# First stage of a cross-attention megakernel: one folded layer norm, keys and context keys by halves, first queries normalised from PSUM, values behind them, loads issued in the order of use

**Profiler page.** The page is one execution under the profiler, slowest core; times in us unless marked ns, Lnnn a source line. Parts: engine busy times, 40 slices in busy tenths (PEclk is TensorE's granted clock), DMA queues, the critical chain, the costliest instruction groups (busy, mean ns, idle before and its releaser), DMA issues.

```text
span 207.2 us, 3620 instructions; the slowest of 8 cores (199.7 to 207.2 us)
## 1 busy us (share of the span) xinstructions
PE 174.1 (84%) x1128; PEld 149.1 (72%) x1128; DVE 139.6 (67%) x523; ACT 120.1 (58%) x364; POOL 64.6 (31%) x96
## 2 busy tenths in 40 slices
PE   4620999989999999889989897976499999998771
PEld 4610288869989999779869786856399986787660
DVE  0455276959997678998886562499866846486571
ACT  2018109975899986879779875862245462542310
POOL 5480054463456240605251000399400201000500
PEclk9975799999999999999999999999679999999997
DMA  3899999982799600000000000000000000000001
GB/s 59 236 219 334 282 267 206 177 223 108 230 311 286 188 3 0 2 3 0 2 0 3 2 0 3 0 0 0 2 0 3 0 0 5 0 0 3 0 2 51
DMA packets 7753, 16.63 MB, mean 80 GB/s; under 512 B 3309, under 2 KB 4918, under 8 KB 7222
## 3 DMA queue, kind: packets, MB, share of 16 engines
q0 software_dynamic: 1840, 8.39, 16.0%
q1 hardware_dynamic: 5894, 8.01, 14.0%
HBM read 18.23 MB, written 0.26 MB: 89 GB/s over the span
## 4 chain that ended last, share of the span: by engine, by line
PE 48%; DVE 21%; ACT 10%; DMA 7%; POOL 5%; issue 4%; SPq 2%; DVEq 0%; ACTq 0%
DMA a_w_kvx<-in_w_kvx 7%; PE ps L650 6%; PE ps L1665 5%; PE ps L773 5%; PE ps L1680 4%; PE ps L746 3%; PE ps L57 3%; PE ps L657 2%; ACT a_p L341 2%; PE ps L760 2%; PE ps L774 2%; PE ps L732 2%; ACT a_y L360 2%; PE ps L1709 2%; PE ps L1724 2%
## 5 line engine op out<-in xcount | busy, mean ns | idle before, releaser
L57 PE MATMUL ps<-ident 128*128 128x128 f32 x178 | 24.3, 290 | 2.8 <-POOL ident L245 2.8
L57 PEld LDWEIGHTS ps<-ident 128*128 128x128 f32 x178 | 23.0, 205 | 4.2 <-POOL ident L245 2.8
L224 POOL TENSOR_TENSOR a_q_rstd<-a_q_var,minus_half 128x8 f32<-128x8 f32 x8 | 13.4, 1677 | 36.2 <-DVE a_q_var L483 36.2
L341 ACT ACTIVATE a_p<-ps,a_top 128x256 f32<-128x256 f32 x32 | 15.2, 475 | 11.1 <-DVE a_top L558 11.0
L746 PE MATMUL ps<-work 128*128 128x256 f32 x64 | 20.3, 399 | 0.3
L773 PE MATMUL ps<-a_pT,work 128*128 128x256 f32 x64 | 17.7, 399 | 3.2 <-ACT a_pxT L352 3.0
L1665 PE MATMUL ps<-w_q,xs_parts 128*128 128x256 f32 x100 | 18.5, 313 | 1.4 <-issue 1.4
L237 POOL TENSOR_SCALAR work<-work,a_q_rstd,a_q_shift 128x128 f32<-128x128 f32 x32 | 16.1, 513 | 8.0 <-DVE a_q_shift L541 8.0
L650 PE MATMUL ps<-w_q,xs_parts 128*128 128x256 f32 x128 | 17.6, 290 | 0.0
L1069 POOL TENSOR_TENSOR late_rstd<-late_mv,minus_half 128x1 f32<-128x1 f32 x6 | 3.4, 571 | 43.4 <-DVE late_mv L1336 43.4
L1665 PEld LDWEIGHTS ps<-w_q,xs_parts 128*128 128x128 f32 x100 | 14.9, 207 | 2.7 <-issue 1.8
(11 more groups left out here) (232 smaller groups left out, 435.4 us busy)
## 6 DMA issues: line engine op xcount, KB each, us to landing
w_q<-in_w_q POOLq DMA_DIRECT2D x8, 512.0 KB, 23.3
late_up<-in_up SPq DMA_DIRECT2D x1, 2304.0 KB, 11.8
a_w_kv<-in_w_kv POOLq DMA_DIRECT2D x2, 1024.0 KB, 15.6
a_w_kvx<-in_w_kvx SPq DMA_DIRECT2D x2, 1024.0 KB, 18.8
a_w_out<-in_w_out POOLq DMA_DIRECT2D x1, 2048.0 KB, 34.9
late_down<-in_down SPq DMA_DIRECT2D x1, 1152.0 KB, 14.1
late_w_kv<-in_a_wkv SPq DMA_DIRECT2D x1, 512.0 KB
x<-in_x SPq DMA_DIRECT2D x1, 256.0 KB, 3.9
```

What stands on the lines that cost most here:

```text
L57: nc.tensor.matmul(bank[:, 0:128], ident[:], ident[:], start=True, stop=True)
L224: nc.gpsimd.tensor_tensor(out, var, minus_half[0:rows, 0:columns], ALU.pow).then_inc(ready, 1)
L341: nc.scalar.activation(p[:, s, t], ps_s[:, t, 0:S], ACT.Exp, bias=top[:, s, t, 0:1], accum_out=total[:, s, t, 0:1])
```

**Timings so far.**

| what | value |
|---|---|
| median of three runs | 209.29 us (208.67 to 210.11) |
| the profiled execution: own time | 208.94 us |
| its span, slowest core | 207.2 us |
| TensorE busy | 174.1 us (84%) |
| VectorE busy | 139.6 us (67%) |
| ScalarE busy | 120.1 us (58%) |
| GpSimd busy | 64.6 us (31%) |
| granted TensorE clock, mean of the slowest core | 0.952 |

**Reference program.**

```python
ln_out = _ln(hidden_states, ln_w, ln_b)
q = _fp8_linear_pertensor(ln_out, wq, wq_scale, q_in_scale).reshape(b, s, g, hpg, d)
q = _ln(q, qln_w, qln_b)
k = _ln(_fp8_linear_pertensor(ln_out, wk, wk_scale, k_in_scale).reshape(b, s, g, d), kln_w, kln_b)
v = _fp8_linear_pertensor(ln_out, wv, wv_scale, v_in_scale).reshape(b, s, g, d)
core = _gqa(q, k, v).reshape(b, s, nh * d)
qx = _ln(_fp8_linear_pertensor(ln_out, wqx, wqx_scale, qx_in_scale).reshape(b, s, g, hpg, d), qxln_w, qxln_b)
kx, vx = jnp.split(jnp.einsum('bsi,oi->bso', cond, w_kv_x), 2, axis=-1)
kx = _ln(kx.reshape(b, sc, g, d), kxln_w, kxln_b)
xout = _gqa(qx, kx, vx.reshape(b, sc, g, d)).reshape(b, s, nh * d)
catq = _div_clamp_fp8(jnp.concatenate([core, xout], axis=-1), proj_smooth)
return jnp.einsum('bsi,oi->bso', catq, wproj) * (proj_in_scale * proj_w_scale)
```

**Modification.**

- The two norms of x become one: the row is scaled by (var·(1+eps)+eps²)^-1/2, and the second pass of statistics, power and normalising goes.
- SyncE loads the context and the context keys' weights, each by halves, ahead of three small parameter loads; the context values' weights are issued only once the context keys' have landed. GpSimd loads the keys' weights by halves, the values' weights once the first half has landed, and the rest of the queries' weights later.
- Context keys of both halves go to one bank, half c on partitions 64c to 64c+63, so statistics, power, normalising and transposes run over 128 rows and half the columns.
- Keys are made, normalised and turned by halves of four groups; the queries of group 0 are read from PSUM instead of from a copy; values and context values come later, behind them.
- The steps start at -2 instead of -6. The filling products of TensorE are 4, 6 and 6 instead of 6 and 8 (besides the first 18).

```diff
-    STEPS = range(-6, NH + 4)
+    STEPS = range(-2, NH + 4)
-    K_BANKS, V_BANKS, CK_BANKS, CV_BANKS = (2, 3, 6, 7), (6, 7, 6, 7), (4, 5), (5, 4)
+    K_BANKS, CK_BANK, V_BANKS = ((2, 3), (6, 7)), 4, (5, 4)
...
-        for dst, src in ((vin[:], P["vin"].rearrange("(t p) n -> p t n", p=128)),
-                         (sca[:], P["sca"].partition_broadcast(128)), (vec[:], P["vec"]),
+        sp.dma_start(vin[:], P["vin"].rearrange("(t p) n -> p t n", p=128)).then_inc(vin_in, 16)
+        for half in range(2):
+            sp.dma_start(ctxT[:, :, half], P["ctxT"].rearrange("(t p) n -> p t n", p=128)).then_inc(ctx_in, 16)
+            cols = slice(half * CHUNK, (half + 1) * CHUNK)
+            sp.dma_start(w_kvx[:, :, cols], P["w_kvx"].rearrange("(t p) n -> p t n", p=128)[:, :, cols]
+                         ).then_inc(w_kx_in, 16)
+        for dst, src in ((sca[:], P["sca"].partition_broadcast(128)), (vec[:], P["vec"]),
                          (inv_smooth[:], P["smooth"])):
             sp.dma_start(dst, src).then_inc(params_in, 16)
...
+        sp.wait_ge(w_kx_in, 32)
+        sp.dma_start(w_kvx[:, :, NG:], P["w_kvx"].rearrange("(t p) n -> p t n", p=128)[:, :, NG:]
+                     ).then_inc(w_vx_in, 16)
...
-        keys_in(0, w_k_in)
+        keys_in(0, w_k0_in)
...
+        keys_in(1, w_k1_in)
         queries_in(0)
         pool.wait_ge(consts_ready, 2)
+        power(mv[:, :, 1], rstd[:], x_var_ready, 1, x_rstd_ready)
         nc.gpsimd.memset(pxT[:], 0.0).then_inc(blocks_zeroed, 1)
-        for i in range(2):
-            power(mv[:, :, 1], rstd[:], x_var_ready, i + 1, x_rstd_ready)
+        pool.wait_ge(w_k0_in, 16)
+        values_in()
         queries_in(1)
-        keys_in(1, w_v_in)
...
+        queries_in(2)
+        power(kx_var[:], kx_rstd[:], kx_var_ready, 1, kx_rstd_ready)
+        keys_power(0)
+        queries_power(0)
+        queries_in(3)
+        output_in()
+        keys_power(1)
+        for g in range(4, G):
             queries_in(g)
...
-            nc.vector.tensor_scalar(mv[:, :, 1], mv[:, :, 1], EPS, None, ALU.add).then_inc(x_var_ready, 1)
+            nc.vector.tensor_scalar(mv[:, :, 1], mv[:, :, 1], 1.0 + EPS, EPS * EPS, ALU.mult, ALU.add
+                                    ).then_inc(x_var_ready, 1)
...
         statistics(x)
-        normalised(0, x)
-        statistics(z)
-        dve.wait_ge(params_in, 64)
+        dve.wait_ge(vin_in, 16)
         input_parameters()
-        normalised(1, z)
+        normalised()
+        dve.wait_ge(params_in, 48)
         parameters()
...
         context_statistics()
         key_statistics(0)
+        context_shifts()
+        first_query_statistics()
+        query_variances()
         input_rounded(3)
+        key_shifts(0)
+        keys_normalised(0)
+        input_low(3)
+        query_shifts(0)
+        first_queries_normalised()
+        keys_out(0)
+        first_queries_out()
+        values_out(0)
         key_statistics(1)
+        values_out(1)
+        key_shifts(1)
+        keys_normalised(1)
...
         rows_transposed()
+        keep_busy(nc, ps[:, 0], ident, 4)
         context_keys()
         keep_busy(nc, ps[:, 0], ident, 6)
-        keys()
-        keep_busy(nc, ps[:, 0], ident, 8)
+        keys(0)
+        queries(0)
+        keys(1)
+        keep_busy(nc, ps[:, V_BANKS[0]], ident, 6)
+        context_keys_transposed()
+        values(0, 0)
+        keys_transposed(0)
+        values(1, 0)
+        queries_transposed(0)
+        values(0, 1)
+        values(1, 1)
         for n in STEPS:
-            if n == -5:
-                context_keys_transposed()
-                context_values(0)
-
+            if n == -2:
+                scores(0)
                 queries(1)
-                keys_transposed()
-                context_values(1)
-            if n == -4:
-                queries_transposed(0)
-                values(0)
-            if n == -1:
-                values(1)
+                for c in range(2):
+                    context_values(c)
+                keys_transposed(1)
```

More of the change, by code:

```diff
@@ L208, in gpsimd, with keys_in, values_in @@
         tick, settle = pool_ticks.tick, pool_ticks.settle
-        def keys_in(which, loaded):
-            nc.gpsimd.dma_start(w_kv[:, :, which], P["w_kv"][which].rearrange("(t p) n -> p t n", p=128)
+        def keys_in(half, loaded):
+            cols = slice(half * CHUNK, (half + 1) * CHUNK)
+            nc.gpsimd.dma_start(w_kv[:, :, 0, cols], P["w_kv"][0].rearrange("(t p) n -> p t n", p=128)[:, :, cols]
                                 ).then_inc(loaded, 16)
+        def values_in():
+            nc.gpsimd.dma_start(w_kv[:, :, 1], P["w_kv"][1].rearrange("(t p) n -> p t n", p=128)
+                                ).then_inc(w_v_in, 16)
         def queries_in(g):
@@ L286, in context_normalised @@
             act.wait_ge(kx_rstd_ready, 1)
[L287 to L290, removed]
+            for j in range(HALF_G):
+                cols = slice(j * HD, (j + 1) * HD)
+                last = nc.scalar.activation(kx_norm[:, cols], ps_kx[:, cols], ACT.Identity, scale=kx_rstd[:, j:j + 1],
+                                            bias=kx_shift[:, j:j + 1])
             last.then_inc(kx_norm_ready, 1)
@@ L299, in context_values_out, with keys_normalised @@
             act.wait_ge(vx_done, c + 1)
-            nc.scalar.activation(vx[:, c * CHUNK:(c + 1) * CHUNK], ps[:, CV_BANKS[c]], ACT.Copy
+            nc.scalar.activation(vx[:, c * CHUNK:(c + 1) * CHUNK], ps[:, V_BANKS[c]], ACT.Copy
                                  ).then_inc(vx_ready, 1)
[L303 to L309, removed]
+        def keys_normalised(half):
+            act.wait_ge(k_shift_ready, half + 1)
+            for j in range(HALF_G):
+                at = half * CHUNK + j * HD
+                last = nc.scalar.activation(k_norm[:, 0, at:at + HD], ps[:, K_BANKS[half][0], j * HD:(j + 1) * HD],
+                                            ACT.Identity, scale=k_rstd[:, half, 0, j:j + 1],
+                                            bias=k_shift[:, half, j:j + 1])
@@ L321, in values_out, with first_queries_normalised, first_queries_out @@
                                  ).then_inc(v0_ready, 1)
+        def first_queries_normalised():
+            act.wait_ge(q_shift_ready, 1)
+            for j in range(4):
+                cols = slice(j * HD, (j + 1) * HD)
+                last = nc.scalar.activation(q_norm[:, 0, cols], ps_q[:, 0, cols], ACT.Identity,
+                                            scale=q_rstd[:, 0, j:j + 1], bias=q_shift[:, j:j + 1])
+            last.then_inc(q_norm0_ready, 1)
+        def first_queries_out():
+            act.wait_ge(qT_done, 1)
+            nc.scalar.activation(qT[:, 0, 0, :], ps_q[:, 0, :], ACT.Identity, scale=q_affine[:, 0, 0:1],
+                                 bias=q_affine[:, 0, 1:2]).then_inc(qT_ready, 1)
@@ L366, in scalar @@
         nc.scalar.activation(exp_warm[:], minus_half[:, 0:1], ACT.Exp).then_inc(exp_warmed, 1)
-        act.wait_ge(params_in, 64)
-        act.wait_ge(blocks_zeroed, 1)
+        act.wait_ge(vin_in, 16)
         act.wait_ge(affine_ready, 1)
         act.wait_ge(zT_done, 1)
-        for i in range(len(KINDS)):
-            input_scaled(i)
+        input_scaled(0)
+        input_scaled(1)
         act.wait_ge(scales_ready, 1)
-        for i in range(3):
-            input_high(i)
-        context_normalised()
+        input_high(0)
+        input_scaled(2)
+        input_high(1)
+        input_scaled(3)
+        input_high(2)
+        context_normalised()
+        input_high(3)
+        context_keys_out()
+        keys_normalised(0)
[4 more added lines that the diff above has]
+        values_out(1)
         for n in STEPS:
-            if n == -4:
-                input_high(3)
-                context_keys_out()
+            if n == -2:
+                exponentials(0)
                 queries_raw(1)
-                context_values_out(0)
+                keys_normalised(1)
                 for c in range(2):
-                    keys_out(c)
-                queries_out(0)
-            if (g := group_at(n, 5)) is not None and g != 1:
+                    context_values_out(c)
+                keys_out(1)
+            if (g := group_at(n, 5)) is not None:
                 queries_raw(g)
-            if n == -5:
-                keys_normalised()
             if g := group_at(n, 2):
                 queries_out(g)
[L393 to L397, removed]
+            if n >= 0 and head(scored(n)):
                 exponentials(scored(n))
+            if n == 0:
+                act.wait_ge(blocks_zeroed, 1)
             if n == NH - 1:
@@ L497, in keys_normalised, with key_statistics @@
[L497 to L502, removed]
-                                               k_stats[:, 1, g, 1:2], k_rstd[:, 1, g:g + 1], ALU.subtract, ALU.mult)
+        def key_statistics(half):
+            for t in range(TT):
+                dve.wait_ge(k_done, 2 * half + t + 1)
```

(86 more changed lines are left out.)

179 lines of the change are left out of this document (86 added, 93 removed).

**Estimate beforehand.** It took the first stage to be bound by TensorE's in-order stream waiting for its first weights, and summed 209.3 - 4.4 (earlier landing) - 1.9 (less filling) + 1.3 (longer chains) = 204.3 us, range 200.3 to 207.8.

**Effect.** The kernel now needs 4.1% more time.

| | before | after |
|---|---|---|
| median (range, runs) | 209.7 us (208.67 to 210.27, 4) | 218.95 us (217.12 to 219.56, 4) |
| ratio, 95% interval | | 1.041 (1.033 to 1.049) |
| span of the profiled execution, slowest core | 207.2 us | 217.7 us |
| TensorE busy | 174.1 us | 176.2 us |
| mean granted TensorE clock, slowest core | 0.952 | 0.929 |

The account below looks back on a forecast made before the run.

Parts of the forecast that it names:

- The context keys' weights were to land at 16 us, 4.4 us sooner: First stage: with about 2.9 MB put ahead of the context keys, their weights land at 16 us instead of 20.4: -4.4 us.
- The parameter loads behind the weights were held to be harmless: First stage: small parameter loads go behind the weights, but rounded inputs are wanted only after the context keys; no cost counted.
- The new order of work was to cost 1.3 us: Values and scores hang on longer chains through VectorE (busy 8.2 us of 10), ScalarE (8.6) and GpSimd's powers: +1.3 us.
- Less filling was to give 1.9 us: Fills of 1.53 and 1.95 us between context keys, keys and queries become two of about 0.8 us: up to -1.9 us.
- The second norm was called off the path: First stage: rows were turned at 13.5 to 14.6 us, so dropping the second norm helps only because the load comes earlier.
- the loop after the scores of head 1: Steady loop, begun with head 1's scores at 51.8 us, would begin near 46.8 and follow unchanged.
- The feared late landing of the values' weights: Strongest way to the other side: they land near 34 us instead of 28, TensorE stands 6 us; about 210.3 us total.

**Why the prediction was wrong.**

It forecast 204.3 us where 218.95 were measured. The slowdown has two causes of like size. The first is the loads: on the slowest core the keys start 4.3 us later than before, at 31.15 us, and after the pause ahead of them TensorE runs at the lower clock, which costs another 2.4 us, 6.7 together. The second is the new order of the work behind the keys: it makes TensorE wait, and takes 4.75 us more on every core, whatever the loads. The rest of the span is 1.0 us shorter on that core, which makes the 10.4 us by which the span grew. In the median core the loads cost 4.2 us (2.2 and 2.0), the order the same 4.75, and the rest 1.2.

- **The context keys' weights were to land at 16 us, 4.4 us sooner; TensorE had them at 22.0 on the slowest core (median 21.6, before 20.5).** The prediction divided the 2.9 MB issued ahead of them by the rate that the trace of before showed, and gave the values' weights a share but no time. Both halves of this failed. The rate didn't hold: from 5 to 10 us the cores drew 163 GB/s on average instead of 259. And 4.0 MB had moved on the slowest core by 22 us, not 2.9, as the values' and the next queries' weights went out at 12.2 us. By that core's own rates 2.9 MB would have taken until about 17.8 us, so as an estimate some 2 of the 6 us missed are the rate and some 4 the added bytes. With the parameters first and the weights in whole loads the rate was 260 and the context keys started at 16.1 us in the median core. That this meets the forecast is in part luck, since 3.5 MB had moved by then. With halves on the same chip it was 219 GB/s and 23.8 us. Whether the smaller rows or the greater number of loads is the reason stays open.
- **The parameter loads behind the weights were held to be harmless; they were not.** They landed at 27.1 us, and TensorE stood 3.65 us for the keys' rounded input, which is made from them. The kernel before with these three loads alone moved behind the weights took 213.1 us against 209.6 (ratio 1.012, 1.005 to 1.019). The change with them put back first took 217.0 us, 2 less, within the scatter of the runs. They are taken in the order of their queue: the Trainium skill, "DMA: Bandwidth & Descriptors", section "Queues, rings and completion order", says that on each DMA engine descriptors are consumed in ring order, and the trace agrees, 16 KB taking 17.7 us behind a megabyte.
- **The pause ahead of the keys cost clock as well, which the prediction left out.** After the long idle time from 10 to 22 us the context keys ran at a granted clock of 0.50 (the lower level, 1.2 GHz); it had risen to 0.94 from 27.5 to 30 us, when TensorE stood waiting, and was back at 0.50 from 31.2 to 36 us for the keys and queries. The 32 products of keys and queries took 8.29 us; with the parameters first, and no pause, 5.67.
- **The new order of work was to cost 1.3 us; this term was mis-sized, and measured 4.75.** At the full clock, with the parameters loaded first, the way from the keys to the scores of head 1 takes 29.75 us for 24.65 us of TensorE work, against 25.01 for 24.39 before: 4.75 us more, nearly all of it waiting. Context values, queries 1 and half the keys' transposes moved behind the first scores (4.8 us of work), but the first scores came only 2.5 us sooner after the keys, and between the scores of head 0 and head 1 now pass 13.18 us instead of 5.96. The keys by halves, normalised from PSUM, make a chain of ScalarE, VectorE and GpSimd steps that TensorE, in order, stands in front of. Two runs show that these steps set the second stretch: with the second half's statistics moved up it shrank from 13.18 to 11.63 us on all eight cores, with GpSimd's powers made into multiplications to 11.90. In the stretch ahead of it, the short powers changed nothing (16.6 us with and without); its waits are for ScalarE's copies by the trace, which no run tested. That VectorE was busy 8.2 and ScalarE 8.6 us of 10 before was read rightly as a warning and priced too low: a busy share doesn't show that the same steps now stand one behind the other.
- **Less filling was to give 1.9 us; it gave about 0.6.** The two fills were put at 0.8 us each. With the parameters first and the weights whole they measured 1.53 us (behind the context keys) and 1.34 us (behind the keys), where the two of before took 1.53 and 1.95. Against that stands a gain that the prediction left out: the eight products of the context keys, their halves now on different partitions, took 3.68 us instead of 5.13.
- **The second norm was called off the path, and dropping it a help only with earlier loads.** Its steps were indeed not on TensorE's path, but its power held GpSimd's next loads back by 3 us. The kernel before with the folded norm alone took 221.4 us beside 212.4 (ratio 1.044), with context keys at 26.5 us instead of 20.5 in the median core, though the cores moved as many bytes: the later loads took bandwidth from the one that TensorE waits for. The Trainium skill, "DMA: Bandwidth & Descriptors", section "Queues, rings and completion order", says that each DMA engine goes round robin between the queues that have work, by packets; these runs fit that, as GpSimd's queue slows SyncE's. In the change itself the values' weights go out at 12.2 us, later than the 10.1 us of before, so this error is not what made it slower.
- **What was right:** the loop after the scores of head 1 stayed nearly the same (153.2 us before and 154.4 after in the median core). The feared late landing of the values' weights did not come: their first product waited 0.96 us, for ScalarE's copy of the context keys.

With the parameters first and the weights whole, the keys start 6 us sooner than before, at 21.5 us in the median core, and the order of work takes 4.75 back; that kernel took 211.98 us beside 212.43 for before on the same chip, no clear difference.

**What to carry to other kernels.**

When work is reordered on an engine that waits in order, list for each product the last copy, statistic or power it needs and lay those steps end to end; the busy shares of the other engines don't tell this. When a stage is shortened, ask which loads its engine issues right after it, and what they take from the load that is waited for. Put small parameters first, and don't split a load into halves without looking at its rate.

**What the runs showed of the hardware.**

- Loading two megabytes of weights by halves (rows of 2 KB) instead of whole (4 KB), with two queues at work, went with a lower mean rate of the cores from 5 to 10 us (219 GB/s instead of 260 on one chip, 204 on another) and a later start of the context keys (23.8 and 21.7 us in the median core instead of 16.1). The mean DMA share was 0.97 with halves and 0.98 with whole loads, so a share near 1 didn't tell the two apart. Row size and number of loads changed together.
- Landings scatter by core, and TensorE's stretches behind them hardly do. In one execution the context keys started between 15.8 and 22.8 us, while the stretch between the first two scores agreed within 0.02 us on all eight cores. The slowest core pays for the scatter.
- GpSimd's power of 128 x 8 elements takes 1.65 us, and 1.05 us for 128 x 4. A multiplication of 128 x 8 in its place takes 0.20 us.
